# First layer of a two-layer attention kernel: batches written out, mask added on VectorE

## The chip, the cores and the metric

The kernel runs on one core of a Trainium2 chip. The metric is device time in microseconds. The kernel before takes 1272.26 us, median of 3 runs (1271.75 to 1275.76). The engines are named as in the profile: PE is TensorE, PEld its weight loads, DVE is VectorE, ACT is ScalarE, POOL is GpSimd, SP issues DMAs.

## What is computed

Two layers on x of shape 8 x 256 x 256, float32. The change is in layer 0 alone; for each of the 8 batches (256 tokens) it computes:

```
xn = layernorm(x)
q, k, v = xn @ Wq.T, xn @ Wk.T, xn @ Wv.T          # 16 heads of 16
scores = q @ k.T / 4;  scores = where(key > query, -inf, scores)
ctx = softmax(scores) @ v;  s = ctx @ Wo.T
hidden = fwht(silu(xn @ W1.T) * (xn @ W3.T));  g = silu(hidden @ W2.T)
x = x + s * g
```

Layer 1 (attention with 16 heads of 128, and a routed mixture of experts with 32 experts) follows and isn't touched.

## The kernel before, in words

`layer0` treats one batch in 16 steps, one per head h. Each engine has a queue of its own and runs a function `step(h, b, a, before)`: b is the batch whose heads are running, a the next one (its normalisation and projections are prepared in b's steps), before the one that ran last (its context, output projection and residual are finished in b's steps). `drive` calls `step` for the batches: batch 0 written out, batches 1 to 6 in a hardware loop of three passes with two batches each, batch 7 written out, then 8 steps that drain the last batch. In the loop a wait compares a semaphore with a register's value. The order of the work is the order of the calls in each engine's `step`; semaphores join the engines.

A matrix product with float32 accuracy is made of three (`split3`): each operand is cut into a high part (written by ACT as fp32r or fp16) and a low part (written by DVE, the difference). So every product has the chain PE, ACT (hi), DVE (lo), PE.

One head goes through these places:
- PE `scores(b, h)`: two matmuls of q and k into the bank `psS[h % 2]`, only the parts with key block not after query block (128 + 256 columns), and a third (L347) that adds the mask on the two diagonal blocks: identity times the mask matrix of 0 and -1e30. It waits for the exp of two heads before.
- DVE `row_max` (L646, L647): two reduces from `psS` into `negmax`, the negated row maximum.
- ACT `exp` (L473, L474): two exps from `psS` with bias `negmax` into `e` (4 buffers), with the row sums.
- PE `e_turn` at step h + 2: transposes `e` into `psT`. ACT `eT_hi` (L480) in the same step writes `eThi`, DVE `eT_lo` (L651) at step h + 3 writes `eTlo` (4 buffers each, fp16).
- PE `pv` (its calls are placed by `values_at`): the product with v into `psC`.

Beside it, every second head: PE `up` makes one of 8 slices of both hidden projections in `psG`; ACT `gate_tanh` (L485), DVE `gate` (L655, L658) gives `hid`; ACT `hid_hi` and POOL `hid_lo` split it at the odd head, PE `down` multiplies.

For the next batch a: DVE `x_stats` at head 0, `x_norm` at 1; PE `x_turn` at 2; ACT `x_hi` and DVE `x_lo` at 3; PE `proj_qk` at 4 and 6, ACT `qk_hi` and DVE `qk_lo` at 5 and 7; PE `proj_v` at 12, ACT `v_hi` and DVE `v_lo` at 13. SP writes q and k to scratch in DRAM and loads them back stacked (`restack`, `load_half`). For the batch before: DVE `finish` part 0 (`rden`) at head 0, 1 (`gf`) at 2, 2 (`ctxn`) at 3, PE `context_turn` at 8, ACT `finish` (`cxhi`) and DVE part 3 (`cxlo`) at 9, PE `out_proj` at 10, DVE part 4 (`sg`) at 11, POOL `residual` at 12, DVE `next_stats` at 14.

DVE's queue in one step is: `row_max(h)`, `eT_lo(h - 3)`, the parts for batch a, `gate` if h is even, the parts for the batch before. ACT's is: `exp(h)`, the parts for a, `gate_tanh` or `hid_hi`, the finish part 0, `eT_hi(h - 2)`, the other finish part.

Of the kernel before, what the change touches and what calls it, by code (L numbers as in the profile page):

```python
# [5 lines left out]
P = 128  # L6
# [15 lines left out]
class Batch:  # L22


    def __init__(self, half, off):
        self.half, self.off = half, off
        self.par = off % 2
        self.n = 2 * half + off
        self.uses = half + off // 2 + 1

    def back(self, k):
        return Batch(self.half, self.off - k)
# [9 lines left out]
def layer0(nc, ctx, t, x2, x2_dram, w, args):  # L42
# [3 lines left out]
    NJ = 8  # L46

# [25 lines left out]
    mag = sb("mag", [P, 2, D])  # L73
    ones = sb("ones", [P, P])
# [8 lines left out]
    eThi = sb("eThi", [P, 4, 384], F16)  # L83
    eTlo = sb("eTlo", [P, 4, 384], F16)
# [51 lines left out]
    first_batch = lambda b: isinstance(b.n, int) and b.n == 0  # L136
# [3 lines left out]
    def drive(eng, prepare, step):  # L140

        def batch(b, a, before):
            for h in range(NH):
                step(h, b, a, before)

        prepare(Batch(0, 0))
        batch(Batch(0, 0), Batch(0, 1), None)
# [3 lines left out]
        batch(Batch(NB // 2 - 1, 1), None, Batch(NB // 2 - 1, 0))  # L153
        for h in range(8):
            step(h, None, None, Batch(NB // 2 - 1, 1))
# [18 lines left out]
    def values_at(h, b, before):  # L174

        if h < 3:
            return [(before, k) for k in ((12, 13), (14,), (15,))[h]] if before is not None else []
        if h < 5 or b is None:
            return []
        return [(b, k) for k in ((0, 1) if h == 5 else (h - 4,))]  # L180

    def of_batch(buf, b):

        tiles = buf[:].rearrange("p (b t) d -> p b (t d)", t=2)
        return tiles[:, b.n] if isinstance(b.n, int) else tiles[:, bass.ds(b.n, 1)].rearrange("p o n -> p (o n)")
# [13 lines left out]
    def _(sp):  # L199
        def value(z):  # L200
            return z if isinstance(z, int) else sp.snap(z)

        def to_scratch(a):
            done = value(a.n + 1)
            for m in range(2):
                wait(sp, stacked[m], value(192 * (a.n - 1)))
                sp.sem_inc(wait_done, 1)
            for i in range(2):
                sp.wait_ge(plo_ok[i], done)
                sp.dma_start(qk_dram[a.par, i].rearrange("a m p s -> p (a m) s"), ch[i][:].rearrange("p a m s -> p (a m) s").bitcast(F32)).then_inc(stored[i][a.par], 16)  # L210

        def load_half(a, m):
            in_scratch = value(16 * a.uses)
            wait(sp, scores_ok, value(16 * (a.n - 1) + 8 * (m + 1)))
            sp.sem_inc(wait_done, 1)
            for i in range(2):
                sp.wait_ge(stored[i][a.par], in_scratch)
# [11 lines left out]
        def store_x2(b):  # L229
            done = b.n + 1 if isinstance(b.n, int) else sp.snap(b.n + 1)  # L230
            sp.wait_ge(x2_ok, done)
# [47 lines left out]
    def _(pe):  # L279
# [41 lines left out]
        def proj_v(a):  # L321
# [3 lines left out]
            elif isinstance(a.n, int) and a.n == 1:  # L325
# [9 lines left out]
        def scores(b, h):  # L335
            wait(pe, exp_ok, 16 * b.n + h - 1)
            if first_batch(b) and h == 0:
                pe.wait_ge(whi_ok, ONES_HI)
            if h % 8 == 0:
# [20 lines left out]
        def pv(b, h):  # L360
# [6 lines left out]
            for j, (i, keys) in enumerate(((0, 0), (1, 0), (1, 1))):  # L367
                part = (slice(None), h % 4, slice(j * P, (j + 1) * P))
# [58 lines left out]
        def step(h, b, a, before):  # L427
# [15 lines left out]
            if a is not None and h in (4, 6):  # L443
                proj_qk(a, (4, 6).index(h))
            if before is not None and at(h, b, 8, 4):
# [1444 lines left out]
```

## Time and profile before

| | |
|---|---|
| median of 3 runs | 1272.26 us |
| the profiled execution, its own time | 1269.15 us |
| its span | 1267.3 us |
| layer 0, first scores to the last batch's exp | 28 to 381 us |
| busy in the span | PE 91%, PEld 82%, DVE 73%, ACT 61%, POOL 47% |

The span runs from the first to the last instruction of the program. Busy time counts records; matmul records overlap, so a busy PE isn't PE at its peak. "Idle before" is the time that an engine stood still ahead of an instruction, with the one that released it.

### The profile page before, as it was taken

How to read it: one execution, taken by the hardware profiler on the slowest of the kernel's cores; microseconds unless marked ns; L12 is line 12 of the kernel's file. 1: busy time of each engine (PE TensorE's matmuls, PEld its weight loads, DVE VectorE, ACT ScalarE, POOL GpSimd, SP SyncE). 2: the span in 40 equal slices, each digit the busy share in tenths (PEclk: the TensorE clock that was granted, in tenths of full speed). 3: DMA queues.
4: the chain of work that ended last, by engine and by line, in shares of the span. 5: the costliest groups of instructions: out<-in, count | busy, mean ns of one | idle time of the engine just before them, and what ended most of it. 6: DMA issues, size and time to landing. Idle time of an engine off the chain costs nothing. (4 is left out here: it accounts for less than half of the span.)

```text
span 1267.3 us, 27823 instructions
## 1 busy us (share of the span) xinstructions
PE 1148.8 (91%) x8702; PEld 1041.5 (82%) x8703; DVE 928.5 (73%) x2158; ACT 771.6 (61%) x2217; POOL 601.3 (47%) x482
## 2 busy tenths in 40 slices
PE   4999988898993697999999996999999999999996
PEld 3888988898892475999999985888888888888885
DVE  7677666667674786677777765888778778777886
ACT  4666656656662355444444435787777778777784
POOL 4112112111112233666666633777778868876631
PEclk7999999999995798999999998999999999999999
DMA  9312221221304902566666694533333332322301
GB/s 246 101 43 77 68 67 53 76 69 43 92 10 170 353 9 82 168 178 179 177 177 176 176 142 101 137 55 69 43 57 71 56 43 36 43 40 39 49 18 42
DMA packets 96954, 121.44 MB, mean 96 GB/s; under 512 B 14416, under 2 KB 84688, under 8 KB 96848
## 3 DMA queue, kind: packets, MB, share of 16 engines
q1 hardware_dynamic: 68192, 77.20, 18.7%
q0 software_dynamic: 26112, 40.39, 18.0%
q10 hardware_dynamic: 2544, 2.49, 0.7%
q8 instruction: 61, 1.00, 0.3%
q14 instruction: 45, 0.37, 0.1%
HBM read 84.12 MB, written 35.91 MB: 95 GB/s over the span
## 5 line engine op out<-in xcount | busy, mean ns | idle before, releaser
L1520 POOL DMA_INDIRECT x<-y_scratch,slots x128 | 217.6, 1700 | 30.8 <-issue 26.6
L1300 POOL DMA_INDIRECT xg<-xn_scratch,ids x160 | 152.8, 955 | 107.3 <-DVE hid_r L1365 93.6
L758 POOL TENSOR_TENSOR hlo<-hid,hhi 128x256 fp32r<-128x256 f32 x64 | 46.9, 733 | 277.2 <-ACT hhi L490 277.2
L1322 PE MATMUL psGr<-xT,wgu 128*128 128x128 f32 x1280 | 172.7, 278 | 3.0 <-issue 2.1
L1322 PEld LDWEIGHTS psGr<-xT,wgu 128*128 128x128 f32 x1280 | 156.8, 193 | 6.0 <-issue 3.2
L1627 ACT ACTIVATE e<-psS,negmax 128x256 f32<-128x256 f32 x256 | 117.8, 473 | 41.7 <-DVE negmax L1699 41.6
L1515 POOL TENSOR_TENSOR vals_lo<-vals,vals_hi 128x512 fp32r<-128x512 f32 x62 | 95.3, 1537 | 80.6 <-ACT vals_hi L1653 80.5
L473 ACT ACTIVATE raw_gate_or_e<-psS,negmax 128x128 f32<-128x128 f32 x128 | 47.1, 368 | 127.6 <-DVE negmax L647 127.6
L1699 DVE TENSOR_REDUCE negmax<-psS 128x2 f32<-128x512 f32 x128 | 87.9, 690 | 43.6 <-PE psS L796 42.0
L1342 ACT ACTIVATE xT<-psXr 128x256 f32<-128x256 f32 x160 | 61.3, 383 | 71.0 <-PE psXr L1313 70.8
L1347 ACT ACTIVATE sil_r<-psGr 128x128 f32<-128x128 f32 x160 | 44.3, 277 | 90.0 <-PE psGr L1322 84.8
L1331 PE MATMUL psDr<-expert_w,hid_r 128*128 x320 | 97.0, 385 | 0.5 <-DVE hid_r L1365 0.5
L1359 DVE COPY wgu<-expert_w 128x512 f32 x160 | 68.8, 430 | 23.9 <-issue 14.4
L1703 DVE TENSOR_TENSOR probs_lo<-probs,probs_hi 128x512 fp32r<-128x512 f32 x64 | 82.2, 1285 | 0.0
L1370 DVE TENSOR_SCALAR y<-psDr,slot_weight 128x256 f32<-128x256 f32 x160 | 76.1, 476 | 5.7 <-DMA y_scratch<-y 5.2
L651 DVE SCALAR_TENSOR_TENSOR eTlo<-psT,eThi 128x384 f16<-128x384 f32 x128 | 70.1, 547 | 9.9 <-ACT eThi L480 9.3
L794 PE MATMUL psS<-k_hi,q_hi 128*128 128x256 f32 x256 | 72.9, 285 | 4.7 <-DVE q_lo L1722 2.8
L794 PE MATMUL psG<-xhi,up_hi 128*128 128x256 f32 x256 | 73.5, 287 | 1.3 <-issue 0.7
L794 PE MATMUL psO<-head_hi,vals_hi 128*128 128x256 f32 x256 | 72.9, 285 | 1.4 <-DVE vals_lo L1744 1.4
L796 PE MATMUL psG<-xhi,up_lo 128*128 128x256 f32 x256 | 73.5, 287 | 0.0
L795 PE MATMUL psG<-xlo,up_hi 128*128 128x256 f32 x256 | 73.1, 286 | 0.0
L796 PE MATMUL psS<-k_hi,q_lo 128*128 128x256 f32 x256 | 72.8, 284 | 0.0
(301 smaller groups left out, 4079.2 us busy)
## 6 DMA issues: line engine op xcount, KB each, us to landing
y_scratch<-y SPq DMA_DIRECT2D x160, 128.0 KB
expert_w<-in_experts SPq DMA_DIRECT2D x4, 3072.0 KB, 24.6
scratch_or_raw<-in_heads SPq DMA_DIRECT2D x16, 512.0 KB, 3.5
q_stack<-qk_scratch SPq DMA_DIRECT2D x96, 64.0 KB, 2.4
k_stack<-qk_scratch SPq DMA_DIRECT2D x90, 64.0 KB, 2.3
qk_scratch<-qch SPq DMA_DIRECT2D x8, 512.0 KB, 3.3
qk_scratch<-kch SPq DMA_DIRECT2D x8, 512.0 KB, 3.2
xg<-xn_scratch,ids POOLq DMA_INDIRECT x160, 3.1
```

The lines of the kernel that those rows point to most:

```text
L794: mm(out, a_hi, b_hi, start=start, stop=False, skip_group_check=skip)
L795: mm(out, a_hi, b_lo, start=False, stop=False, skip_group_check=skip)
L796: return mm(out, a_lo, b_hi, start=False, stop=stop, skip_group_check=skip)
L1300: pool.indirect_dma_start(xg[:, n % RING], None, routed["xn_dram"], bass.IndirectOffsetOnAxis(ap=ids[:, n:n + 1], axis=0)).then_inc(gather ...
L1322: m = pe.matmul(psG[b.k % 2][:, P * j:P * (j + 1)], wgu[:, b.k % 2, 256 * c + P * j:256 * c + P * (j + 1)], xT[:, b.k % 2, c * P:(c + 1) * ...
L1331: pe.matmul(psD[b.k % 2][:, 0:256], hid[:, b.k % 2], w[:, bass.ds(owner_of(pe, regs, b), 1), 512:768].rearrange("p o n -> p (o n)"), start ...
L1370: dve.tensor_scalar(y[:, b.yq], psD[b.k % 2][:, 0:256], weight[:, b.k % 4:b.k % 4 + 1], None, ALU.mult).then_inc(y_ok, 1)
L1515: pool.tensor_tensor(vslo[:, s.n % 2], vs[:], vshi[:, s.n % 2].bitcast(F32), ALU.subtract).then_inc(vslo_ok, 1)
L1520: pool.indirect_dma_start(f[:, tile], None, routed["y_dram"], bass.IndirectOffsetOnAxis(ap=routed["slots"][:, tile, k:k + 1], axis=0), com ...
L1627: m = act.activation(e[:, c], psS[b][:, 256 * i:256 * i + 256], ACT.Exp, bias=negmax[:, c:c + 1], accum_out=den[:, c:c + 1])
L1699: dve.tensor_reduce(negmax[:, 2 * b:2 * b + 2], psS[b][:].rearrange("p (i k) -> p i k", i=2), AX.X, ALU.max, negate=True).then_inc(max_ok, 1)
L1703: dve.tensor_tensor(plo[:], probs[:], phi[:].bitcast(F32), ALU.subtract).then_inc(plo_ok, 1)
```

## The change

It does four things. The loop is gone, all 8 batches are written out, and waits are on constants. PE no longer adds the mask: DVE's `tensor_tensor_reduce` reads the scores and a row of masks (mask, zeros, mask), writes -(scores + mask) into a new buffer `below` in SBUF (2 buffers) and the minimum of it into `negmax`; ACT's exp reads `below` with scale -1. PE `scores` waits for the row maximum of two heads before, and DVE `row_max` for the exp of two heads before. `eThi` and `eTlo` have 8 buffers. The steps in which parts for the next and the last batch run are moved.

```
@@ drive @@
-        with eng.Fori(0, (NB - 2) // 2) as i:
-            batch(Batch(i, 1), Batch(i, 2), Batch(i, 0))
-            batch(Batch(i, 2), Batch(i, 3), Batch(i, 1))
+        for n in range(NB):
+            batch(Batch(n), Batch(n + 1) if n + 1 < NB else None, Batch(n - 1) if n > 0 else None)
@@ values_at @@
-        if h < 3:
-            return [(before, k) for k in ((12, 13), (14,), (15,))[h]] if before is not None else []
-        if h < 5 or b is None:
+        if h < 4:
+            return [(before, 12 + h)] if before is not None else []
+        if h < 6 or b is None:
             return []
-        return [(b, k) for k in ((0, 1) if h == 5 else (h - 4,))]
+        return [(b, k) for k in ((0, 1) if h == 6 else (2, 3) if h == 7 else (h - 4,))]
@@ sync: step @@
-            if before is not None and at(h, b, 12, 7):
+            if before is not None and at(h, b, 14, 7):
                 store_x2(before)
@@ tensor: scores @@
-            wait(pe, exp_ok, 16 * b.n + h - 1)
+            wait(pe, max_ok, 16 * b.n + h - 1)
-            mm(out[:, P:3 * P], q[:, P:2 * P], k, start=False, stop=False, skip_group_check=True)
-            diagonal = out[:].rearrange("p (i two s) -> p i two s", i=2, two=2)[:, :, 0]
-            mm(diagonal, t["ident_r"][:], t["mask_r"][:].unsqueeze(1).to_broadcast([P, 2, P]),
-               start=False, stop=True, skip_group_check=True).then_inc(scores_ok, 1)
+            mm(out[:, P:3 * P], q[:, P:2 * P], k, start=False, stop=True, skip_group_check=True).then_inc(scores_ok, 1)
@@ tensor: step @@
-            if a is not None and h in (4, 6):
+            if a is not None and h in (5, 7):
-            if before is not None and at(h, b, 8, 4):
+            if before is not None and at(h, b, 9, 4):
                 context_turn(before, b, a)
-            if before is not None and at(h, b, 10, 5):
+            if before is not None and at(h, b, 12, 5):
                 out_proj(before)
-            if a is not None and h == 12:
+            if a is not None and h == 14:
                 proj_v(a)
@@ scalar: exp, eT_hi @@
-            act.activation(e[:, h % 4, 0:P], psS[h % 2][:, 0:P], ACT.Exp, bias=negmax[:, h, 0:1], accum_out=den[:, b.par, 0, h:h + 1])
+            act.activation(e[:, h % 4, 0:P], below[:, h % 2, 0:P], ACT.Exp, bias=negmax[:, h, 0:1], scale=-1.0, accum_out=den[:, b.par, 0, h:h + 1])
-            wait(act, pv_ok, 16 * b.n + h - 3)
+            wait(act, pv_ok, 16 * b.n + h - TURNED + 1)
@@ scalar: step @@
-                if a is not None and h in (5, 7):
+                if a is not None and h in (6, 8):
-                if a is not None and h == 13:
+                if a is not None and h == 15:
                     v_hi(a)
-            if before is not None and at(h, b, 9, 4):
+            if before is not None and at(h, b, 10, 4):
                 finish(before, 1)
@@ vector: row_max @@
-            dve.tensor_reduce(negmax[:, h, 0:1], psS[h % 2][:, 0:P], AX.X, ALU.max, negate=True)
-            dve.tensor_reduce(negmax[:, h, 1:2], psS[h % 2][:, P:384], AX.X, ALU.max, negate=True).then_inc(max_ok, 1)
+            wait(dve, exp_ok, 16 * b.n + h - 1)
+            dve.sem_inc(wait_done, 1)
+            for i, cols in ((0, slice(0, P)), (1, slice(P, 384))):
+                m = dve.tensor_tensor_reduce(below[:, h % 2, cols], psS[h % 2][:, cols], t["mask"][:, cols], -1.0, -MASKED,
+                                             ALU.add, ALU.min, negmax[:, h, i:i + 1])
+            m.then_inc(max_ok, 1)
@@ vector: step @@
-                    if h in (5, 7):
+                    if h in (6, 8):
-                    if h == 13:
+                    if h == 15:
                         v_lo(a)
-            if before is not None and h == 3:
+            if before is not None and at(h, b, 4, 3):
                 finish(before, 2)
-            if before is not None and at(h, b, 9, 4):
+            if before is not None and at(h, b, 10, 4):
                 finish(before, 3)
-            if before is not None and at(h, b, 11, 6):
+            if before is not None and at(h, b, 13, 6):
                 finish(before, 4)
-            if b is not None and before is not None and h == 14:
+            if b is not None and before is not None and b.n < NB - 1 and h == 15:
                 next_stats(before)
+            if b is None and h == 0:
+                next_stats(before.back(1))
@@ gpsimd @@
-            if before is not None and at(h, b, 12, 7):
+            if before is not None and at(h, b, 14, 7):
                 residual(before)
+            pool.memset(t["mask"][:, P:2 * P], 0.0)
```

## Rows read from the trace of the kernel before

**Rows 1.** The page: busy us (share of the span) xinstructions of each engine.
```profile
PE 1148.8 (91%) x8702; PEld 1041.5 (82%) x8703; DVE 928.5 (73%) x2158; ACT 771.6 (61%) x2217; POOL 601.3 (47%) x482
```

**Rows 2.** PE's waits, 30 to 381 us: us in total, times, longest.
```profile
PE psC L794 <- DVE eTlo L651: 11.0, 12, 1.4
PE psM L794 <- DVE xlo L614: 6.6, 7, 1.0
PE psM L794 <- DVE cxlo L695: 5.2, 7, 0.8
```

**Rows 3.** DVE's waits, the same stretch.
```profile
DVE raw_gate_or_e L655 <- ACT raw_gate_or_e L485: 44.9, 60, 1.3
DVE negmax L646 <- PE psS L347: 13.0, 18, 2.9
...
DVE eTlo L651 <- ACT eThi L480: 6.7, 10, 0.7
```

**Rows 4.** DVE's timeline, L646, batch 4 (heads 0,2,3,4,5,6,9,10,13,15; next): start, us, [idle before].
```profile
207.39 0.28 DVE L646 TENSOR_REDUCE negmax<-psS 128x1 f32<-128x128 f32 x1
...
213.44 0.29 DVE L646 TENSOR_REDUCE negmax<-psS 128x1 f32<-128x128 f32 x1 [0.29 <-PE psS L347]
...
216.79 0.28 DVE L646 TENSOR_REDUCE negmax<-psS 128x1 f32<-128x128 f32 x1
...
220.07 0.28 DVE L646 TENSOR_REDUCE negmax<-psS 128x1 f32<-128x128 f32 x1
...
222.73 0.28 DVE L646 TENSOR_REDUCE negmax<-psS 128x1 f32<-128x128 f32 x1
...
225.42 0.28 DVE L646 TENSOR_REDUCE negmax<-psS 128x1 f32<-128x128 f32 x1
...
233.51 0.28 DVE L646 TENSOR_REDUCE negmax<-psS 128x1 f32<-128x128 f32 x1
...
236.88 0.28 DVE L646 TENSOR_REDUCE negmax<-psS 128x1 f32<-128x128 f32 x1
...
244.62 0.29 DVE L646 TENSOR_REDUCE negmax<-psS 128x1 f32<-128x128 f32 x1 [0.74 <-PE psS L347]
...
250.63 0.27 DVE L646 TENSOR_REDUCE negmax<-psS 128x1 f32<-128x128 f32 x1
...
254.62 0.29 DVE L646 TENSOR_REDUCE negmax<-psS 128x1 f32<-128x128 f32 x1 [2.92 <-PE psS L347]
```

**Rows 5.** The timeline of head 4 of batch 4, DVE and ACT.
```profile
220.27 0.41 DVE L647 TENSOR_REDUCE negmax<-psS 128x1 f32<-128x256 f32 x1
...
220.72 0.37 ACT L473 ACTIVATE raw_gate_or_e<-psS,negmax 128x128 f32<-128x128 f32 x1 [1.20 <-DVE negmax L647]
...
221.53 0.38 ACT L485 ACTIVATE raw_gate_or_e<-psG 128x256 f32<-128x256 f32 x1
...
221.94 0.42 DVE L655 SCALAR_TENSOR_TENSOR raw_gate_or_e<-raw_gate_or_e,psG 128x256 f32<-128x256 f32 x1 [0.79 <-ACT raw_gate_or_e L485]
```

**Rows 6.** DVE's timeline, L646, batch 7, heads 5 to 7.
```profile
355.87 0.28 DVE L646 TENSOR_REDUCE negmax<-psS 128x1 f32<-128x128 f32 x1
...
356.87 0.28 DVE L646 TENSOR_REDUCE negmax<-psS 128x1 f32<-128x128 f32 x1
...
360.03 0.28 DVE L646 TENSOR_REDUCE negmax<-psS 128x1 f32<-128x128 f32 x1
```

**Rows 7.** Groups of instructions, 27 to 400 us: busy us, mean ns | idle before.
```profile
L347 PE MATMUL psS<-mask_r,ident_r 128*128 128x256 f32 x128 | 36.3, 284 | 0.0
```

**Rows 8.** The same view: two ScalarE copies, from SBUF and from PSUM.
```profile
L490 ACT ACTIVATE hhi<-hid 128x256 fp32r<-128x256 f32 x64 | 26.7, 417 | 0.0
...
L485 ACT ACTIVATE raw_gate_or_e<-psG 128x256 f32<-128x256 f32 x64 | 24.6, 384 | 2.2 <-PE psG L796 2.2
```

**Rows 9.** Groups of DVE instructions: a two-source one, and the smallest one.
```profile
L658 DVE SCALAR_TENSOR_TENSOR hid<-raw_gate_or_e,psG 128x256 f32<-128x256 f32 x64 | 26.9, 421 | 2.2
...
L1183 DVE MATCH_VALUE_LOAD rest<-best,key 128x8 f32 x16 | 1.3, 81 | 0.0
```

More of the change, by code:

```diff
@@ L22, with __init__ @@
 class Batch:
[L25 to L29, printed above, removed]
+    def __init__(self, n):
+        self.n = n
+        self.par = n % 2
+        self.uses = n // 2 + 1
     def back(self, k):
-        return Batch(self.half, self.off - k)
+        return Batch(self.n - k)
 def wait(eng, sem, value):
@@ L73, in layer0 @@
     mag = sb("mag", [P, 2, D])
+    below = sb("below", [P, 2, 384])
     ones = sb("ones", [P, P])
@@ L82, in layer0 @@
     ctxn, gf, sg = (late[:, 512 * i:512 * i + 512] for i in range(3))
-    eThi = sb("eThi", [P, 4, 384], F16)
-    eTlo = sb("eTlo", [P, 4, 384], F16)
+    eThi = sb("eThi", [P, TURNED, 384], F16)
+    eTlo = sb("eTlo", [P, TURNED, 384], F16)
     cxhi = sb("cxhi", [P, 2, S], F32R)
@@ L229, in store_x2 @@
         def store_x2(b):
-            done = b.n + 1 if isinstance(b.n, int) else sp.snap(b.n + 1)
-            sp.wait_ge(x2_ok, done)
+            sp.wait_ge(x2_ok, b.n + 1)
             sp.sem_inc(wait_done, 1)
@@ L324, in proj_v @@
                 pe.wait_ge(wlo_pool, VO_LO)
-            elif isinstance(a.n, int) and a.n == 1:
+            elif a.n == 1:
                 pe.wait_ge(plo_ok[1], 2)
@@ L478, in eT_hi @@
             act.wait_ge(eT_ok, 16 * b.n + h + 1)
-            wait(act, pv_ok, 16 * b.n + h - 3)
-            act.activation(eThi[:, h % 4], psT[h % 2][:, 0:384], ACT.Copy, scale=TOP).then_inc(eThi_ok, 1)
+            wait(act, pv_ok, 16 * b.n + h - TURNED + 1)
+            act.activation(eThi[:, h % TURNED], psT[h % 2][:, 0:384], ACT.Copy, scale=TOP).then_inc(eThi_ok, 1)
         def gate_tanh(b, j):
@@ L501, in prepare @@
             act.activation(mag[:], raw_vo[:, 0], ACT.Abs).then_inc(whi_ok, 1)
-            act.activation(t["ident_r"][:], t["ident"][:], ACT.Copy).then_inc(whi_ok, 1)
-            act.activation(t["mask_r"][:], mask, ACT.Copy).then_inc(whi_ok, 1)
+            act.activation(t["mask"][:, 0:P], mask, ACT.Copy).then_inc(whi_ok, 1)
+            act.activation(t["mask"][:, 2 * P:], mask, ACT.Copy).then_inc(whi_ok, 1)
             qk_hi(a, 0)
@@ L592, in x_stats @@
                 dve.wait_ge(start_in, 32)
-            elif isinstance(a.n, int) and a.n == 1:
+            elif a.n == 1:
                 dve.wait_ge(x_in, 16)
@@ L645, in row_max @@
             dve.wait_ge(scores_ok, 16 * b.n + h + 1)
[L646 to L647 removed]
+            if first_batch(b) and h == 0:
+                dve.wait_ge(whi_ok, ONES_HI)
+                dve.wait_ge(zeroed, 3)
+            wait(dve, exp_ok, 16 * b.n + h - 1)
[4 more added lines that the diff above has]
+            m.then_inc(max_ok, 1)
         def eT_lo(b, h):
             dve.wait_ge(eThi_ok, 16 * b.n + h + 1)
[L651 removed]
+            dve.scalar_tensor_tensor(eTlo[:, h % TURNED], psT[h % 2][:, 0:384], TOP, eThi[:, h % TURNED], ALU.mult, ALU.subtract).then_inc(eTlo_ok, 1)
         def gate(b, j):
@@ L1804, in build @@
         with ExitStack() as c0:
-            t["ident_r"] = sb(c0, "ident_r", [P, P], F32R)
-            t["mask_r"] = sb(c0, "mask_r", [P, P], F32R)
+            t["mask"] = sb(c0, "mask_rows", [P, 3 * P])
             w = {
```

40 lines of the change are left out of this document (15 added, 25 removed).

## The prediction

> **What bounds the kernel now.** I read four views, in this order. The page first: PE is busy for 91% of the span [rows 1], which looks like a kernel bound by TensorE. The waits of the first layer (30 to 381 us) second, because the change touches nothing else; they say something different. PE waits there for results of DVE: 11.0 us ahead of the value products (L794 on `psC`), 6.6 us ahead of the query projection, 5.2 us ahead of the output projection [rows 2]. DVE waits for PE's scores for only 13.0 us in all, 18 times in 128 heads, and for ScalarE's tanh 44.9 us [rows 3]. An engine that hardly ever finds its next scores missing is the one that sets the pace. The third view is DVE's timeline, read as a clock: the start of L646 is the start of a head on DVE. From 207.39 to 254.62 a batch passes [rows 4], 47.23 us with a wait of 2.92 us at its end; that wait comes after the jump back of the loop, and without it a batch takes 44.2 us, of which only 0.29 + 0.74 us is wait for PE. Batches 1 to 6 repeat it within 0.1 us (two of them with such a jump). So 43 of 44.2 us are a chain of DVE and ACT: the in-order queue of DVE, with the stops in it for ScalarE.
>
> The fourth view shows what such a stop is made of [rows 5]. In an even head: row maximum at 220.07 [rows 4], exp at 220.72 (+0.65), tanh at 221.53 (+0.81), gate at 221.94 (+0.41), next head at 222.73 (+0.79): 2.66 us, in which DVE stands still for 0.79 us. A plain odd head takes 1.00 us, and the even one behind it 3.16 us [rows 6], since ScalarE, still at the odd head's work, starts its exp 0.47 us later than it could. These are the units: even 2.66, even behind a 1.00 us head 3.16, odd 1.00.
>
> **The change part by part, with DVE's chain as the ruler.**
>
> *The mask leaves PE.* One matmul per head goes, 36.3 us of busy time that overlaps its neighbours [rows 7]. PE isn't what paces here, so I cost this gain at nothing; what hides it is DVE's chain. PE also gets its score bank back after the row maximum, not after the exp; that too helps only PE. What is late next for PE is `hid` of the head before, again DVE.
>
> *The new order of a batch (batches 1 to 6), at unchanged prices.* Heads 0 and 1 take 6.05 us now [rows 4]. In the new order head 15 is long (values and statistics), so ScalarE has caught up at head 0 and DVE's wait for `eThi` there goes (6.7 us in 10 times [rows 3]); x_norm stays, PE's scores are no longer late at head 2: 3.36 + 1.66 = 5.02. Head 2 stays at 3.35. Heads 3 and 4 together: 3.28 + 2.66 now, 2.69 + 3.25 then, as the context step (0.59) only moves. A head that has to wait for a projection on ScalarE costs 2.69 if odd (head 5, 222.73 to 225.42: 0.65 to exp, 0.81 for exp, 0.62 for ScalarE's copy, 0.61 for DVE's part). Moved to an even head behind a short one, the projection shares the wait for exp: 0.47 late + 0.65 + 0.81 + 0.62 + 0.61, then 0.79 for the gate = 3.95. So heads 5 + 6 go from 2.69 + 2.69 = 5.4 to 1.00 + 3.95 = 4.95, and 7 + 8 likewise. Head 9 now waits for `cxhi` (3.37 us, 233.51 to 236.88), heads 10 to 12 take 7.74, heads 13 and 14 take 6.01 [rows 4]. Then: 9 is short (1.00), 10 has that step behind its gate (3.79), 11 is 1.00, 12 is 3.16, 13 is 1.59 (it takes the `sg` step), 14 is 2.70. Head 15 grows from 0.99 to 3.36: 2.70 with the values, 0.66 for the statistics. New sum 5.02 + 3.35 + 2.69 + 3.25 + 4.95 + 4.95 + 1.00 + 3.79 + 1.00 + 3.16 + 1.59 + 2.70 + 3.36 = 40.8. That is 3.4 us less per batch, 20.4 for six. The first batch by the same units gains 1.2, the last 1.4 (fewer parts to move); 0.4 is given back where the statistics of batch 6 land in the drain.
>
> *The loop goes.* Two jumps back cost DVE 1.9 and 3.0 us (3.99 us from 250.63 to 254.62 less one head of 0.99 is the second [rows 4]); both go: 4.9. Straight code could stall on instruction fetch; batch 0 and batch 7 are straight code already and run at the same units [rows 6], so I add nothing, at most 1 us per new batch. Order and loop together: 20.4 + 1.2 + 1.4 - 0.4 + 4.9 = 27.5 us gained.
>
> *exp reads SBUF in place of PSUM.* Nearest rows: a 128x256 ScalarE copy from SBUF is 417 ns, one from PSUM 384 [rows 8], so 33 ns, 66 for the two exps of a head. Of 16 heads, 14 have their exp in the chain: 8 x 14 x 0.066 = 7.4 us lost. The Trainium skill ("VectorE: DVE Perf Modes", section on the TRN2 errata) gives ScalarE a fixed 224 cycles from SBUF and 172 from PSUM, 43 ns more; by that it would be 9.7. The row is smaller, and the row is used.
>
> *Row maximum and mask in one DVE instruction.* No row shows this instruction. Each head now runs 128 and 256 elements per partition through a reduce, 0.28 and 0.41 us [rows 4, 5]. The lower bound of the extra cost is 0: a two-source instruction of 256 elements from PSUM and SBUF is 421 ns [rows 9], so a gain is excluded. Upper bound: half rate. The 128 elements more of the second reduce cost 0.13 us, so 384 elements at half rate cost 0.39 more per head. In between: the minimum has to be written out besides the tile. The nearest row is the smallest helper instruction of DVE, 81 ns [rows 9]; two per head make 0.16, which I take. It counts in 12 of 16 heads (behind a short head the even one waits for ScalarE's leftover work and absorbs it), 12 x 6 + 11 + 10 = 93 times: 14.9 us lost. Both ends: 0 and (0.39 + 0.16) x 93 = 51 us.
>
> *The rest.* Eight turned buffers in place of four and later value products free PE and ScalarE of waits they hardly have: nothing, DVE hides it. The new wait of DVE for exp two heads back (buffer `below`): behind it stand `eTlo` and the gate, but that exp ended at least a head earlier: nothing; if ScalarE fell a head behind, 0.5 us a head. On SP, `k` goes to scratch one head later, and the copy back has heads 9 to 15 for it (some 17 us by the units above; PE's waits name no landing of a stack after the first batch). The store of x2 moves by two heads and still stands ahead of the load of the second half, which isn't needed for eight more heads. Of both: nothing, and a wait of PE at head 0 if the copy came late. POOL's extra fill at the start stands ahead of work that waits for ScalarE anyway: nothing.
>
> **Sum:** -27.5 + 7.4 + 14.9 = -5.2 us. The profiled execution took 1269.15 us with a span of 1267.3; it would take 1264. The median of the runs is 1272.26, 3.1 higher, so I forecast **1267**.
>
> **Rivals.** (1) *The fused instruction is dearer.* Break-even is at 0.16 + 5.2/93 = 0.22 us per head; above it the kernel is slower than before. If each read-out also has to wait for the pipe to empty (DVE's records overlap their successors by 0.08 us: one starts at 220.07 and is 0.28 us long, the next starts at 220.27 [rows 4, 5]), it is 0.32 per head: 1282. At half rate, 0.55: 1303. For it: an unseen instruction, 256 times, in the pacing queue. Against: every two-source row seen runs at full rate. Chance 0.27, of which 0.1 for half rate. The Trainium skill ("DVE: opcode table, instruction layouts, handler registers and perf-mode slots", datapath and trigger behaviour) says of programs that feed a result back to an earlier stage that they have bubbles, one of them at half throughput, and of one that a stage keeps for itself that it has none; a running minimum could be of the second kind. (2) *It costs no more than the reduce:* 1267 - 15 = 1252, chance 0.14. (3) *PE is the bound after all,* as its 91% says. Then the mask's 0.115 us x 128 = 14.7, the waits 11.0 + 6.6 + 5.2 and the jumps' 4.9 all come back: 1230. Against it: DVE finds its scores ready 110 times in 128. Chance 0.04. (4) *The new order doesn't pay*, since heads I counted separately hold each other up: the gain of 3.4 a batch halves, 1277 or, with a cheap fused instruction, 1270. Chance 0.12. The forecast has 0.43.
>
> **How the numbers follow.** What a measurement can tell from no change is 0.3%, 3.8 us: 1268.4 to 1276.1. The forecast's own range is 1260 to 1272, some 0.72 of its 0.43 below 1268.4: 0.31. With rivals 2 and 3 and a little of 4 that gives faster 0.50; within 0.3%: 0.12 + 0.06 = 0.18; slower 0.32. The range runs from 1249 (rival 2 less 3 us) to 1288 (rival 1 short of half rate); outside are PE as bound and half rate, with their neighbours under 0.2.
>
> **What would show it.** In the profile after: the start-to-start time of a batch on DVE (44.2 now; 43.6 if the sum holds, 40.8 plus the two prices); even heads 6 and 8 near 4 us; DVE's wait for PE's scores still under 2 us a batch, else rival 3; the new instruction's records against 0.28 and 0.41 us, and whether a second record follows it; exp longer by 33 ns each; no wait of 2 to 4 us at the ends of batches 2 and 4. Wrong would make it above all the fused instruction's price: each 0.04 us per head is 3.7 us.

## The result and the profile after

| | before | after |
|---|---|---|
| median of the timed runs, us | 1272.78 (1271.75 to 1275.76, 4 runs) | 1257.93 (1257.02 to 1259.57, 4 runs) |
| ratio, 95% interval | 1 | 0.9887 (0.9870 to 0.9904) |
| the profiled execution, us | 1269.15 | 1259.57 |
| its span, us | 1267.3 | 1257.7 |

The change gains 14.8 us by the medians (12 to 17 by the interval) and 9.6 us by the two profiled executions. The execution that was profiled of the kernel before is 3.6 us below the median of its runs, that of the changed one 1.6 us above. What follows takes differences between traces, and so explains the 9.6; the other 5 us are in no trace. The forecast was 1267, a gain of 5.2. The measured time lies inside its range (1249 to 1288), but the gain is almost three times as large.

The page of the changed kernel, busy time and instructions:

```profile
PE 1146.1 (91%) x8574; PEld 1028.5 (82%) x8575; DVE 935.4 (74%) x2414; ACT 777.4 (62%) x2217; POOL 600.8 (48%) x483
```

Against [rows 1] PE has 128 matmuls fewer, the masks, and only 2.7 us less busy time; DVE has 256 instructions more, one per fused instruction. By shares nothing has happened. The waits of layer 0 (27 to 372 us), in total, times and longest:

```profile
DVE raw_gate_or_e L648 <- ACT raw_gate_or_e L471: 30.2, 44, 1.3
DVE eTlo L644 <- ACT eThi L466: 23.2, 36, 1.3
...
PE psG L789 <- DVE hid L651: 9.5, 15, 0.9
...
PE psF L789 <- POOL hlo L752: 6.2, 15, 0.8
DVE below L638 <- PE psS L334: 5.8, 13, 0.5
...
PE psT L342 <- DVE eTlo L644: 5.0, 14, 1.1
```

DVE's wait for tanh fell from 44.9 to 30.2 us, that for `eThi` rose from 6.7 to 23.2 (in the even head behind a short one, such as 6, 10 and 12, `eTlo` now waits 0.7 us for the `eThi` that ScalarE writes at the end of the odd step), that for PE's scores fell from 13.0 to 5.8 [rows 3]. PE's three waits of [rows 2] are gone from the top; in their place PE waits for `hid`, again DVE's, and behind it for `hlo` of POOL. The same two engines pace the layer, with less standing still.

DVE's timeline of batch 4, the starts of L638 (the new row maximum) for heads 0, 1, 2, 5, 6, 7, 8, 10, 11, 14, 15 and head 0 of the next batch:

```profile
202.50 0.27 DVE L638 CUSTOM_DVE_ANT_0 below<-psS,mask_rows 128x128 f32<-128x128 f32 x1
205.82 0.23 DVE L638 CUSTOM_DVE_ANT_0 below<-psS,mask_rows 128x128 f32<-128x128 f32 x1
207.43 0.28 DVE L638 CUSTOM_DVE_ANT_0 below<-psS,mask_rows 128x128 f32<-128x128 f32 x1
...
216.91 0.28 DVE L638 CUSTOM_DVE_ANT_0 below<-psS,mask_rows 128x128 f32<-128x128 f32 x1
217.93 0.28 DVE L638 CUSTOM_DVE_ANT_0 below<-psS,mask_rows 128x128 f32<-128x128 f32 x1
222.03 0.28 DVE L638 CUSTOM_DVE_ANT_0 below<-psS,mask_rows 128x128 f32<-128x128 f32 x1
223.52 0.29 DVE L638 CUSTOM_DVE_ANT_0 below<-psS,mask_rows 128x128 f32<-128x128 f32 x1 [0.38 <-PE psS L334]
...
228.18 0.28 DVE L638 CUSTOM_DVE_ANT_0 below<-psS,mask_rows 128x128 f32<-128x128 f32 x1
232.14 0.28 DVE L638 CUSTOM_DVE_ANT_0 below<-psS,mask_rows 128x128 f32<-128x128 f32 x1
...
238.07 0.28 DVE L638 CUSTOM_DVE_ANT_0 below<-psS,mask_rows 128x128 f32<-128x128 f32 x1
241.39 0.29 DVE L638 CUSTOM_DVE_ANT_0 below<-psS,mask_rows 128x128 f32<-128x128 f32 x1 [0.48 <-PE psS L334]
244.84 0.27 DVE L638 CUSTOM_DVE_ANT_0 below<-psS,mask_rows 128x128 f32<-128x128 f32 x1
```

A batch is 42.33 us (244.84 - 202.50), in each of batches 1 to 6, where [rows 4] had 44.2 and 47.23 with a jump. Head 5 takes 1.02 us, head 6 4.10 (217.93 to 222.03), head 10 3.96, head 15 3.45; DVE waits 0.38 + 0.48 = 0.86 us for PE's scores.

Inside a head, the same timeline:

```profile
228.18 0.28 DVE L638 CUSTOM_DVE_ANT_0 below<-psS,mask_rows 128x128 f32<-128x128 f32 x1
228.39 0.08 DVE L638 DVE_READ_ACCUMULATOR2_ANT negmax<- 128x1 f32 x1
228.39 0.42 DVE L638 CUSTOM_DVE_ANT_0 below<-psS,mask_rows 128x256 f32<-128x256 f32 x1
228.73 0.08 DVE L638 DVE_READ_ACCUMULATOR2_ANT negmax<- 128x1 f32 x1
```

The fused instruction runs at full rate, 0.28 and 0.42 us beside the reduce's 0.28 and 0.41 [rows 4, 5]. The read-out that was assumed is there, 0.08 us. But it starts at the very time at which the next fused instruction starts. From the first record to the end of the second fused instruction's place in the queue (228.18 to 228.73) it is 0.55 us, and the two reduces took 0.53 (220.07 to the end of 0.41 behind 220.27, less the 0.08 by which a record overlaps its successor). The price is 0.02 us a head, not 0.16.

Groups of instructions of layer 0 (busy us, mean ns | idle before):

```profile
L638 DVE CUSTOM_DVE_ANT_0 below<-psS,mask_rows 128x256 f32<-128x256 f32 x128 | 53.7, 419 | 0.0
L638 DVE CUSTOM_DVE_ANT_0 below<-psS,mask_rows 128x128 f32<-128x128 f32 x128 | 35.8, 279 | 5.8 <-PE psS L334 5.8
...
L638 DVE DVE_READ_ACCUMULATOR2_ANT negmax<- 128x1 f32 x256 | 21.2, 83 | 0.0
```
```profile
L460 ACT ACTIVATE raw_gate_or_e<-below,negmax 128x256 f32<-128x256 f32 x128 | 63.3, 495 | 0.0
...
L459 ACT ACTIVATE raw_gate_or_e<-below,negmax 128x128 f32<-128x128 f32 x128 | 51.1, 399 | 107.1 <-DVE negmax L638 107.0
...
L460 ACT ACTIVATION_READ_ACCUMULATOR raw_gate_or_e<-below,negmax 128x1 f32 x128 | 24.0, 188 | 0.0
L459 ACT ACTIVATION_READ_ACCUMULATOR raw_gate_or_e<-below,negmax 128x1 f32 x128 | 24.0, 188 | 0.0
```

By starts in the two traces the whole divides like this (us):

| stretch | before | after | difference |
|---|---|---|---|
| span's start to the first row maximum | 30.0 | 31.9 | +1.9 |
| first to last row maximum of layer 0 | 349.65 | 332.85 | -16.8 |
| to the normalisation of layer 1 | 20.4 | 19.6 | -0.8 |
| to the first transpose of gathered rows (`psXr`) | 106.45 | 106.6 | +0.2 |
| routed experts, to layer 1's first query matmul (`psQ`) | 264.4 | 270.2 | +5.8 |
| to the end | 496.45 | 496.5 | 0 |

So layer 0 gains three times what was forecast, and the routed experts, which no line of the diff touches, take 6 us of it back. The experts' stage is a hardware loop on every engine, 19 passes of 8 blocks. A pass is 12.55 us before and 12.8 after. Both facts had to be explained. The first row of the table isn't put down to the change: with the same layer 0 it was 30.8 us in a later trace.

### The profile page after: what moved, and what is told of

Its sections match the earlier page's. It is cut to its first block and busy times, and to the rows that moved or that the text cites. A ratio compares the mean times of both kernels' runs of the same rounds, so it can differ in the third digit from the quotient of the medians.

```text
span 1257.7 us, 27287 instructions
## 1 busy us (share of the span) xinstructions
PE 1146.1 (91%) x8574; PEld 1028.5 (82%) x8575; DVE 935.4 (74%) x2414; ACT 777.4 (62%) x2217; POOL 600.8 (48%) x483
## 5 line engine op out<-in xcount | busy, mean ns | idle before, releaser
L1622 ACT ACTIVATE e<-psS,negmax 128x256 f32<-128x256 f32 x256 | 118.0, 473 | 41.5 <-DVE negmax L1694 41.4
L459 ACT ACTIVATE raw_gate_or_e<-below,negmax 128x128 f32<-128x128 f32 x128 | 51.1, 399 | 107.1 <-DVE negmax L638 107.0
L644 DVE SCALAR_TENSOR_TENSOR eTlo<-psT,eThi 128x384 f16<-128x384 f32 x128 | 71.0, 555 | 24.5 <-ACT eThi L466 23.2
L1354 DVE COPY wgu<-expert_w 128x512 f32 x160 | 72.1, 451 | 22.2 <-issue 11.7
L638 DVE CUSTOM_DVE_ANT_0 below<-psS,mask_rows 128x128 f32<-128x128 f32 (+1 forms) x256 | 80.0, 349 | 5.8 <-PE psS L334 5.8
L790 PE MATMUL psS<-k_lo,q_hi 128*128 128x256 f32 x256 | 72.6, 284 | 0.0
```

Of the source, the lines that this page charges most:

```text
L638: m = dve.tensor_tensor_reduce(below[:, h % 2, cols], psS[h % 2][:, cols], t["mask"][:, cols], -1.0, -MASKED, ALU.add, ALU.min, negmax[:, ...
L790: mm(out, a_hi, b_lo, start=False, stop=False, skip_group_check=skip)
L1622: m = act.activation(e[:, c], psS[b][:, 256 * i:256 * i + 256], ACT.Exp, bias=negmax[:, c:c + 1], accum_out=den[:, c:c + 1])
```

## The experiments

### Writing the loop out alone

```
-        with eng.Fori(0, (NB - 2) // 2) as i:
-            batch(Batch(i, 1), Batch(i, 2), Batch(i, 0))
-            batch(Batch(i, 2), Batch(i, 3), Batch(i, 1))
+        for n in range(NB):
+            batch(...)
```

> The kernel before with its loop written out, nothing else. Theory A (DVE and ACT pace the first layer, the fused row maximum is nearly free): all batches 1 to 6 take 44.2 us from L646 to L646, the waits of 1.8 and 2.9 us at the ends of batches 2 and 4 are gone, in all 4.9 us: 1268 beside 1272.8. Theory B (PE paces the layer, the mask matmul and PE's waits are the price): the same 4.9 us here. Theory C (straight code stalls on instruction fetch): a batch above 44.5 us, or no gain.

1271.54 us, ratio 0.998 (0.9968 to 0.9993). In layer 0 the two jumps' waits are gone: every batch is 44.1 us, and first to last row maximum takes 343.0 us, 6.7 less than before. Of these 6.7, 1.1 are head 0 of batch 0 and not the loop: it takes 3.7 us in the trace before, where TensorE's granted clock is 0.50 at that head (29.5 to 32 us), and 2.7 us here, where it is 1.00. The experts' stage is 271.9 us, 7.5 more. The gain was real and was given back elsewhere, which neither theory had foreseen.

### The mask on DVE alone, in the old order

The loop written out, and of the change only the mask's part.

```
+            for i, cols in ((0, slice(0, P)), (1, slice(P, 384))):
+                m = dve.tensor_tensor_reduce(below[:, h % 2, cols], psS[h % 2][:, cols], t["mask"][:, cols], ...)
```

> Loop written out and the mask moved to DVE, old order, 4 turned buffers. Theory A: the mask alone costs time: 0.02 us per head for the fused instruction and 0.066 for the two exps from SBUF, in nearly all 16 heads, so 1.1 to 1.3 us per batch, 45.4 us a batch, 8 to 10 us more than the loop written out alone: about 1277. Theory B: 128 matmuls of 0.115 us less on PE: 15 us less, about 1253.

1283.18 us, ratio 1.0062 (1.0041 to 1.0082): alone, this part makes the kernel slower. Batches 4 to 6 take 44.95 us, 0.85 more than with the loop alone; batches 1 to 3 take 45.8, 46.7 and 46.1, since head 2 there takes 4.2 to 4.8 us instead of 3.36. The view of stretches of time shows why (the last three columns are PE's granted clock, the DMA share and GB/s):

```profile
78.00:79.40 1.40, 0.00 (x0) 0.00 (x0) 1.40 (x8) 0.46 (x3) 0.15 (x1) 1.00 0.03 5
...
80.00:83.00 3.00, 3.00 (x16) 3.00 (x16) 1.14 (x6) 1.82 (x7) 0.73 (x1) 0.50 0.01 3
```

PE had stood still for 1.5 us, waiting for `eTlo`; then its granted clock is 0.50, the lower of its two levels, and the matmuls of `psG` start 0.21 us apart instead of 0.12. DVE's wait for tanh in head 2 is 1.67 us, where the usual one in an even head is 0.85. The same low clock stands at head 2 of batches 2 and 3 (126 to 131 and 172.5 to 175.5 us), and at none of batches 4 to 6. PE's wait of 1.5 us for `eTlo` stands in all six; why the clock falls behind it in only three isn't shown. The three batches are 3.8 us longer in sum than three of 44.95. The total is above what the forecast's prices gave (1277), although the steady batch is cheaper than by them (45.4).

### The new order alone, mask on PE

The loop written out, the moved steps and the 8 turned buffers; row maximum and mask as before.

> The changed kernel with the mask still on PE and the plain row maximum (loop written out, new order, 8 turned buffers). Theory A: a batch takes 40.8 us on DVE plus up to 0.9 us in which PE, with 40.1 us of work of its own, is late; 41.0 to 41.7, so 5 to 9 us less than the changed kernel: 1249 to 1253. Theory B: 15 us more than the changed kernel, 1273.

1252.82 us, ratio 0.9829 (0.9805 to 0.9854), 5 us faster than the whole change. A batch is 41.78 us. Head by head the forecast's units hold: heads 5 and 6 0.99 and 3.97 (1.00 and 3.95 forecast), head 10 3.84 (3.79), head 13 1.59 (1.59), head 15 3.36 (3.36). One does not, head 14, forecast at 2.70 and measured at 3.84. DVE's timeline of this kernel, the starts of heads 14 and 15 and of head 0 behind them:

```profile
190.40 0.29 DVE L636 TENSOR_REDUCE negmax<-psS 128x1 f32<-128x128 f32 x1
194.24 0.29 DVE L636 TENSOR_REDUCE negmax<-psS 128x1 f32<-128x128 f32 x1 [1.08 <-PE psS L337]
197.60 0.28 DVE L636 TENSOR_REDUCE negmax<-psS 128x1 f32<-128x128 f32 x1
```

1.08 us of it is a wait for the scores of head 15: PE has the value projection in step 14 now, ahead of them (12 matmuls into `psM` from 192.17 to 193.69 us in this trace, the scores right behind). In the changed kernel, without the mask's matmul, the same wait is 0.48.

### The changed kernel with a third matmul back on PE

```
+            mm(diagonal, t["ident_r"][:], t["zero_r"][:].unsqueeze(1).to_broadcast([P, 2, P]),
+               start=False, stop=True, skip_group_check=True).then_inc(scores_ok, 1)
```

> The changed kernel with the third matmul per head back on PE, with a matrix of zeros in place of the mask (the mask itself stays on DVE). Theory A: PE has 38.3 + 1.8 us of work in a batch of 42.3, so at most 0.5 us a batch, 0 to 4 us in all: 1258 to 1262. Theory B: 128 x 0.115 = 15 us more, 1273.

1261.30 us, ratio 0.9898 (0.9876 to 0.992): 3.4 us more than the changed kernel, and 42.72 us a batch, 0.39 more. DVE's wait for PE in this kernel's layer 0, which was 5.8 us in 13 times:

```profile
DVE below L645 <- PE psS L338: 8.9, 13, 0.9
```

So PE does not bound (that would have been 14.7 us), but it isn't free either: two places in a batch wait for it, above all head 14, which grows from 3.32 to 3.69 us.

### Two more tiny instructions per head on DVE

```
             m.then_inc(max_ok, 1)
+            for i in range(2):
+                dve.tensor_copy(idle[:, 32 * b.n + 2 * h + i:32 * b.n + 2 * h + i + 1], t["neg_half"][:, i:i + 1])
```

> The changed kernel with two copies of one element per partition behind the fused row maximum of each head on DVE, written to a tile nobody reads. Such a copy follows its neighbour by some 0.07 us, so 0.14 us per head of real queue time: what the prediction had charged for the two read-outs. If DVE paces as counted there (12 of 16 heads pay), a batch goes from 42.33 to 44.0 us and the whole to about 1271. If PE or ScalarE paces, a batch stays under 42.8.

1263.36 us in one run, batches of 42.73 us, +0.40. DVE's timeline of this kernel, heads 5 and 6:

```profile
217.11 0.42 DVE L639 CUSTOM_DVE_ANT_0 below<-psS,mask_rows 128x256 f32<-128x256 f32 x1
217.45 0.08 DVE L639 DVE_READ_ACCUMULATOR2_ANT negmax<- 128x1 f32 x1
217.45 0.21 DVE L643 COPY idle<-neg_half 128x1 f32<-128x1 f32 x2
217.58 0.55 DVE L647 SCALAR_TENSOR_TENSOR eTlo<-psT,eThi 128x384 f16<-128x384 f32 x1
...
218.59 0.21 DVE L643 COPY idle<-neg_half 128x1 f32<-128x1 f32 x2
219.28 0.56 DVE L647 SCALAR_TENSOR_TENSOR eTlo<-psT,eThi 128x384 f16<-128x384 f32 x1 [0.47 <-ACT eThi L467]
```

The two copies take 0.13 us of the queue (217.45 to 217.58), and in head 6 they lie in DVE's wait for `eThi`. They lengthen a batch by 0.40 / 0.13 = 3 heads' worth, not by the 1.7 us expected: the odd heads are 0.12 longer, the even ones behind them 0.11 shorter. This doesn't test the forecast's weight of 12 heads in 16. The copies stand behind the semaphore that releases exp, so in heads 2 to 4 they fall into DVE's stops for ScalarE, and these heads stay as long as they were (3.36, 2.78, 3.36 us); the read-outs stand ahead of it and would hold up exp. What the run shows is that queue time behind the row maximum is cheap.

### exp from PSUM

```
-            act.activation(e[:, h % 4, 0:P], below[:, h % 2, 0:P], ACT.Exp, ..., scale=-1.0, ...)
+            act.activation(e[:, h % 4, 0:P], psS[h % 2][:, 0:P], ACT.Exp, ...)
```

> The changed kernel with exp reading the scores in PSUM as before (PE's scores wait for that exp again); the fused instruction still runs, with a mask of zeros, so the causal mask is left out of the computation. If ScalarE's longer exp from SBUF is on the path 14 times a batch, a batch falls from 42.33 to 41.5 us and the whole by 7 us to about 1251. If it lies beside other work, nothing.

1253.30 us in one run; 41.67 us a batch, 0.66 less than the changed kernel, 5.3 over eight. ScalarE's groups in this kernel:

```profile
L460 ACT ACTIVATE raw_gate_or_e<-psS,negmax 128x256 f32<-128x256 f32 x128 | 60.2, 470 | 0.0
L459 ACT ACTIVATE raw_gate_or_e<-psS,negmax 128x128 f32<-128x128 f32 x128 | 47.2, 369 | 109.3 <-DVE negmax L638 108.8
L460 ACT ACTIVATION_READ_ACCUMULATOR raw_gate_or_e<-psS,negmax 128x1 f32 x128 | 26.1, 204 | 0.0
L459 ACT ACTIVATION_READ_ACCUMULATOR raw_gate_or_e<-psS,negmax 128x1 f32 x128 | 25.3, 198 | 0.0
```

This kernel leaves out the causal mask (zeros in its place); the instructions and their sizes are the same. From SBUF the exps are 30 and 25 ns longer, but their read-outs are 10 and 16 ns shorter (188): 0.03 us a head instead of 0.066 by the records, and 0.66 / 16 = 0.04 by the batch.

This kernel also prices the fused instruction by itself. Beside the new order alone it differs in two things: the fused instruction in place of the reduces, and no mask matmul on PE. In batch 4 head 14 is 0.37 us shorter (3.84 to 3.47), which is the matmul's place; the other 15 heads are 0.27 us longer in sum, mostly 0.02 to 0.03 each.

### Two attempts to go on

Since DVE stands still for tanh in each even head, the gate was put one head later (with the mask on DVE, then on PE).

```
-                if h % 2 == 0:
+                if h % 2 == 1:
                     gate(b, h // 2)
```

> The changed kernel with DVE's gate one head later (odd heads), and the high and low parts of hid at the next even head, ahead of exp on ScalarE. If the stop of DVE for exp and tanh in every even head is what sets the pace, it goes, a plain pair of heads falls from 4.3 to about 3 us on DVE and PE becomes the bound with 38.3 us of work a batch: 38.5 to 40 us a batch, 1232 to 1242 in all. If the stop only moves (tanh late for the odd head too), 41.5 or more.

> As the run before, with the mask on PE and the plain row maximum. With DVE out of the way PE's mask matmul is worth its 0.115 us: 16 x 0.115 = 1.8 us a batch more than the run before, 40.3 to 41.8 us, 12 to 15 us in all. If DVE still paces, it is no slower than the run before.

1324.11 us, ratio 1.0397 (1.037 to 1.0424), and 1320.03 us, ratio 1.0368 (1.0338 to 1.0398). Neither gain came. The other branch of each expectation did ("41.5 or more": batches 1 to 6 take 49.8 to 52.6 us; "no slower than the run before": 4 us less), but neither foresaw that the kernels would be 46 to 50 us slower than the one before. The waits of the first one, 27 to 430 us:

```profile
DVE below L639 <- PE psS L334: 95.5, 46, 4.7
...
PE psG L792 <- DVE hid L652: 71.4, 48, 3.6
```

PE's next slice of the hidden projections writes the one bank `psG`, and has to wait until `hid` has been made from it. With the gate a head later that ring (up, tanh, gate, up) is longer than two heads. PE stands 71 us in it, and DVE 95 us for the scores queued behind. Read so, DVE's stop for tanh is the price of a ring with one buffer, not slack; a second bank for `psG` wasn't tried. The ring isn't the whole of it. After such a wait TensorE's granted clock is down: at 230.69 us PE has waited 2.36 us for `hid`, and from 230.5 to 233.5 us the clock is 0.50. This comes about twice in a batch, and from 80 to 430 us the mean is 0.94, where it is 1.00 in the changed kernel (80 to 350 us). How the loss divides between ring and clock isn't shown.

### Where the experts' 6 us went: TensorE's code, or the time of arrival

All kernels so far with layer 0 written out have passes of 12.8 us. To the 1252.82 us version, 64, 128 and 192 semaphore increments were added in PE's stream ahead of the experts' loop, to move its code; and the new order and the 8 buffers were put into the kernel before with its loop kept.

```
+        for _ in range(64):
+            pe.sem_inc(filler, 1)
```

> The version with the new order and the mask on TensorE (1252.82 us), with 64 increments of a semaphore that nobody waits for put into TensorE's stream ahead of the loop of the routed experts, where TensorE waits for the first gathered rows anyway. In question is why the experts' loop takes 12.8 us a pass in every kernel whose layer 0 is written out, and 12.55 us in the kernel before. Theory A (the place of the loop's code in TensorE's instruction stream decides): moving the code by 64, 128 or 192 instructions takes at least one of the three back to 12.55 us a pass, that is 19 x 0.25 = 4.8 us, and that kernel is at about 1248 us; the other two may stay at 12.8. Theory B (something else of the kernels with the loop written out, such as the earlier arrival at the stage or the memory traffic in it): all three stay at 12.8 us a pass and at 1253 us.

> As the run with 64 increments, with 128. Theory A: one of the three at 12.55 us a pass and about 1248 us. Theory B: 12.8 us a pass, 1253 us.

> As the run with 64 increments, with 192. Theory A: one of the three at 12.55 us a pass and about 1248 us. Theory B: 12.8 us a pass, 1253 us. If none of the three differs from the version without them, A falls in this form.

> The kernel before with the new order and the eight turned buffers alone: the loop of layer 0 stays a loop and the mask stays on TensorE. Batches inside the loop should be 41.8 us plus the jumps' 1.9 and 3.0 us, so layer 0 some 5 us longer than with the loop written out (first row maximum to the last 326.3 + 4.9 = 331 us). Theory A (place of the experts' code): TensorE's stream ahead of the experts differs from the kernel before by one instruction, so a pass takes 12.55 us again and the whole is 1252.8 + 4.9 - 6 = about 1252 us. Theory B (earlier arrival at the stage): passes of 12.8 us, about 1258 us. If writing the loop out had been worth its 4.9 us, this kernel is at 1257 to 1258 us too.

| | us | ratio, 95% | a pass, us |
|---|---|---|---|
| PE +64 | 1254.23 | 0.9864 (0.9840 to 0.9888) | 12.8 |
| PE +128 | 1265.24 | 0.9944 (0.9924 to 0.9963) | 12.8 |
| PE +192 | 1272.65 | 1.0005 (0.9987 to 1.0022) | 12.8 |
| order in the loop | 1255.32 | 0.9861 (0.9835 to 0.9887) | 12.55 |

PE's code place changes nothing in a pass. The increments were not hidden, as had been assumed: with 64, 128 and 192 the way to the first `psXr` is 3.3, 12.1 and 22.2 us longer, so 0.14 to 0.16 us each once the slack is used up. The kernel with 192 arrives at the experts at 506.2 us, as the kernel before (506.5), and still takes 12.8 a pass; the one with the order in the loop arrives 17 us earlier and takes 12.55. The time of arrival is out. What is left is something that the written-out layer leaves in another engine's stream.

### VectorE's code, ScalarE's code

What differs in a pass is DVE's first copy behind its jump back. Two successive passes, DVE's timeline, first the kernel before, then the changed one:

```profile
596.09 0.43 DVE L1359 COPY wgu<-expert_w 128x512 f32 x1 [0.34 <-issue]
...
608.62 0.43 DVE L1359 COPY wgu<-expert_w 128x512 f32 x1 [0.34 <-issue]
```
```profile
594.71 0.62 DVE L1354 COPY wgu<-expert_w 128x512 f32 x1 [0.45 <-PE psGr L1317]
...
607.53 0.62 DVE L1354 COPY wgu<-expert_w 128x512 f32 x1 [0.45 <-PE psGr L1317]
```

The pass is 12.53 and 12.82 us; the copy behind the jump is 0.19 us longer and stands behind 0.11 us more of idle time, in sum the pass's 0.29. So VectorE's stream was moved, by 9, 73 and 201 instructions, and ScalarE's by 87, in one run each.

```
         regs = [dve.alloc_register(f"expert{j}") for j in range(2)]
+        for _ in range(9):
+            dve.sem_inc(filler, 1)
```

> The version with the new order and the mask on TensorE (1252.8 us), with 9 increments of a semaphore that nobody waits for in VectorE's stream ahead of the loop of the routed experts. The three kernels with TensorE's stream moved kept 12.8 us a pass, and the kernel with the loop of layer 0 kept has 12.55 us whatever its time of arrival, so neither TensorE's code nor the arrival decides. In the slow passes VectorE's first copy of expert weights behind the jump back stands with 604 ns and 429 ns idle before it, in the kernel before with 441 and 343 ns. Theory A (the place of VectorE's loop code decides): one of 9, 73 and 201 brings the copy back to 430 to 440 ns and the pass to 12.55 us, 201 surely, since it restores the place of the kernel before modulo 256 instructions. Theory B (ScalarE's place decides, which jumps at the same time): all three at 12.8 us, and the one with ScalarE's stream moved at 12.55. Theory C (neither, something else that the kept loop leaves behind): all four at 12.8 us. The total is 1253 us at 12.8 us a pass and 1248 at 12.55, plus what the increments themselves delay.

> As the run with 9 increments on VectorE, with 73 (the place of the kernel before modulo 128 instructions). A: 12.55 us a pass if 128 instructions are the grain or a multiple of it. B and C: 12.8 us.

> As the run with 9 increments on VectorE, with 201 (the place of the kernel before modulo 256 instructions). A: 12.55 us a pass. B and C: 12.8 us.

> The same kernel with 87 increments in ScalarE's stream ahead of the experts' loop (ScalarE's place of the kernel before modulo 256 instructions), none on VectorE. A and C: 12.8 us a pass. B: 12.55 us.

| increments | us | first copy behind the jump, mean ns of 19 | a pass, us |
|---|---|---|---|
| none | 1252.82 (4 runs) | 613 | 12.8 |
| DVE 9 | 1252.42 | 612 | 12.8 |
| DVE 73 | 1249.59 | 427 | 12.55 |
| DVE 201 | 1260.56 | 427 | 12.55 |
| ACT 87 | 1252.38 | 620 | 12.8 |

Nothing else differs between these kernels. The place of VectorE's loop in its own instruction stream decides: 73 instructions later the copy is 0.43 us again, 128 more leave it so (and cost 11 us ahead of the loop). The Trainium skill ("Runtime: NRT & Kernel Launch", section on instruction fetch mechanics) says that instructions come in blocks of 256 and that a taken branch to a block out of the window has to wait for a fetch. A cost behind a jump back that comes and goes with the place of the code agrees with that; no run here shows where a block ends.

### The same for the changed kernel, and the best version

> The changed kernel, with 72 increments of a semaphore that nobody waits for in VectorE's stream ahead of the loop of the routed experts (its stream is 385 instructions longer there than that of the version with the mask on TensorE, so 72 puts the loop where 73 put it there). If the place of VectorE's loop code is what lengthened the experts' passes in the changed kernel too: 12.55 us a pass, the stage from the first transpose of gathered rows to the first matmul of layer 1's queries 4 to 5 us shorter than 270.2, the whole 1253 to 1254 us. If the changed kernel's longer passes had another cause: 1258 us.

> The version with the new order, eight turned buffers, loop written out, mask on TensorE and 73 increments on VectorE, which in one look ran 12.55 us a pass and 1249.6 us. By both readings the fastest of this study: 1249 us, ratio to the kernel before 0.980 to 0.983, 3 us below the same version without the increments (1252.8) and 9 us below the changed kernel (1257.9).

With 72 increments the changed kernel takes 1253.84 us, ratio 0.9844 (0.9826 to 0.9863), 4.1 less than without. DVE's timeline, the copy behind the jump in two passes:

```profile
591.89 0.43 DVE L1357 COPY wgu<-expert_w 128x512 f32 x1 [0.34 <-issue]
...
604.43 0.43 DVE L1357 COPY wgu<-expert_w 128x512 f32 x1 [0.34 <-issue]
```

12.54 us a pass, and the stage is 266.1 us instead of 270.2. The best version (new order, 8 turned buffers, loop written out, mask on PE, 73 increments) takes **1249.39 us, ratio 0.9815 (0.9798 to 0.9832)**, 23 us below the kernel before. Beside the same order in the kept loop, with short passes in both, it is 5.9 us faster (1255.32): that is about what writing the loop out is worth. By the traces layer 0 is 6.9 us shorter (333.2 and 326.3), of which 1.1 is again head 0 of batch 0 with its clock. In the kept loop the jumps take 1.9 and 1.1 us, and the batches behind them 1.4 and 0.7 us more, with the granted clock at 0.50 at their starts (158 to 162.5 and 245 to 248 us).

Of the stage's 264.4 us before, 2 to 4 us are still not won back in the kernels with short passes. The middle passes aren't it. From the transpose of block 0 to that of block 8 (of 160) it is 13.0 us before and 13.1 to 14.9 in these (but for the 201 increments, which stand in it); from that of block 144 to `psQ` 37.5 before and 38.6 to 40.4. The granted clock differs there too: from 17 to 10 us ahead of `psQ` it is 1.00 before and 0.76 to 0.80 in these. Which is cause and which effect isn't shown, and this stays open.

## Why the prediction was wrong, point by point

**What bounds the kernel: right.** DVE and ACT pace layer 0, the batch's time on DVE is the clock, and PE as the bound is refuted by the matmul put back (3.4 us, not 14.7).

**The order: right in its mechanism, a little large.** Forecast 40.8 us a batch, measured 41.78 with the mask still on PE. Every unit of the sum but one is within 0.16 us; the missing 1.0 us is the wait for PE's scores of head 15 (1.08). The step "what is late next" was answered for DVE and ACT, and not for PE behind the moved value projection. Order and loop together gave 23.4 us of layer 0 (349.65 - 326.3), of 27.5 forecast, and 1.1 of the 23.4 is the clock at head 0 of batch 0.

**The loop: right in layer 0, wrong in the whole.** Forecast 4.9 us; 6.7 in layer 0 of the first experiment, 5.6 without the 1.1 us at head 0 of batch 0; 5.9 for the whole with equal passes in the experts. "I add nothing" for straight code was said of layer 0, and there it holds. The 19 x 0.25 = 4.8 us came at the jump of another stage, whose code was moved.

**exp from SBUF: right in sign, 7.4 forecast, 5.3 measured.** The exps' 33 ns came out (31 and 28 against the 368 and 467 ns of the kernel before), in part by luck: of the two rows compared [rows 8] one is a copy from SBUF, the other (L485) the tanh from PSUM, so they differ in more than the memory. The shorter read-outs behind the exps were not looked for. The estimate of 9.7 us by the figures of the Trainium skill ("VectorE: DVE Perf Modes", section on the TRN2 errata) is further off.

**The fused instruction: the step that failed.** Forecast 0.16 us in 12 of 16 heads, 14.9 us. Measured 0.02 us: its records are the reduce's, and the read-out stands beside the next instruction. At the forecast's own count that is 93 x 0.02 = 1.9 us, 13.0 less, and the forecast's sum would have been -18.2 us. The choice between two bounds went "by the nearest row", the smallest instruction, and that row did give the record's length (81 ns, measured 83). It didn't give what such a record takes from the queue. The number of paying heads is not the error: the 0.27 us a batch between the order alone and the kernel with exp from PSUM is 0.02 in 12 to 14 heads, where 12 were forecast.

**The mask off PE: forecast 0, measured 3.** 42.72 - 42.33 = 0.39 us a batch, 3.4 us by the medians. "It isn't what paces" is true of the batch and not of its two places where DVE waits for PE.

By batch the parts close: 41.78 (order alone) + 0.66 (exp) - 0.39 (PE) + 0.27 (the fused instruction) = 42.32, measured 42.33.

**The number against the mechanism.** The fused instruction alone was charged 13.0 us too much, but the forecast missed the medians by 9 us only, since other errors ran the other way: order and loop were expected to give 4 to 5 us more than they did, and the 5.8 us of the experts' stage were not in the sum at all. That is luck, not accuracy.

**The rivals.** The second (the fused instruction costs no more than the reduce, 1252) had the right price and would have been nearest in layer 0; the experts' passes put the kernel at 1257.9 instead, and with VectorE's loop moved it is at 1253.8. The first, the third and the fourth didn't come. The fourth's second time is a slip: with a fused instruction as cheap as in rival 2, its 1277 would be 1262, not 1270.

## What to carry to other kernels

The engine that paces can be read as a clock, and heads costed by the units of its own timeline came out within a few per cent, but for one that waited for another engine; so ask for each moved step what comes late on the other engines too. For an instruction with a second record, look for what the queue pays (start to start), not for the record's length. After any change of code ahead of a short hardware loop, compare one pass of that loop before and after: code that nobody edited can cost or give back some us. Where a few heads of one kernel are longer than their fellows, read TensorE's granted clock there before looking for another cause.

## What the runs showed of the hardware that was not expected

- The accumulator read-out of a fused VectorE instruction (83 ns, 256 times) starts together with the next instruction and costs the queue nothing that shows: 0.55 us for two fused instructions with read-outs, 0.53 for two reduces.
- ScalarE's exp is 25 to 30 ns longer from SBUF than from PSUM, its read-out 10 to 16 ns shorter.
- In the experts' loop the first copy behind VectorE's jump takes 0.43 or mostly 0.62 to 0.64 us, by the place of the loop's code: 0.25 us in each of 19 passes. Moving TensorE's or ScalarE's code changed nothing.
- A semaphore increment in TensorE's own stream takes 0.14 to 0.16 us (between 64, 128 and 192 of them).
- With the mask on DVE in the old order TensorE stood still for 1.5 us, and from 80 to 83 us its granted clock was 0.50: matmuls of 256 columns started 0.21 us apart instead of 0.12, and one head of DVE's chain grew from 3.36 to 4.18 us. The same wait came in batches 4 to 6, and there the clock stayed at 1.00.
